# Channel-mixing stage reordered over the batches, and last dense stage, both with products in 16-bit halves

### Which function is being tuned?

```python
# end of layer 0: group norm, output projection, channel mixing
att = ((a4 - m) * jax.lax.rsqrt(var + EPS)).reshape(b, l, E) * gn_w + gn_b
x = x + att * g @ Wo.T
xn2 = _ln(x, ln2_w, ln2_b)
sx2 = _token_shift(xn2, state[:, i0])
xk = xn2 + sx2 * ffn_maa_k
xr = xn2 + sx2 * ffn_maa_r
rr = jax.nn.sigmoid(xr @ ffn_Wr.T)
kk = jnp.square(jax.nn.relu(xk @ ffn_Wk.T))
x = x + rr * (kk @ ffn_Wv.T)
...
# start of layer 1
Q = (hidden_states @ Wq.T)
...
# end of layer 3
attn_out = attn_out @ out_w + out_b + residual
out = rmsnorm(attn_out, postnorm_w)
out = jax.nn.gelu(out @ mlp_w1 + mlp_b1) @ mlp_w2 + mlp_b2
return out + residual
```

### What was edited?

Both stages hold each weight and each input of a dense product as two float16 tensors, a high half (rounded by ScalarE) and a low half (the remainder, by VectorE or GpSimd); weights are scaled by 32 first, and the drains divide by 32. Each float32 matmul becomes three float16 ones (high x high, high x low, low x high). The small products with mean matrices stay float32. In the channel mixing the list of products is reordered: the query product of batch b-1 stands in batch b, the out product of b+1 behind key of b, and value of b comes last. GpSimd takes over the group norm's elementwise work from batch 1 on, the squares of the keys and the query's low half; ScalarE takes the group norm's scale and offset. Key and value share one pair of halves (ms). In the last stage the weights come in nine pieces of 1 MB through two float32 buffers, and the MLP's hidden values are computed twice by ScalarE, in float32 and as the high half.

The core of the diff:

```diff
+WSCALE = 32.0
...
+class Halves:
...
+    def __init__(self, hi, lo):
+        self.hi, self.lo = hi, lo
+    def __getitem__(self, at):
+        return Halves(self.hi[at], self.lo[at])
+def split_pairs(pairs):
+    return [p for l, r in pairs for p in ((l.hi, r.hi), (l.hi, r.lo), (l.lo, r.hi))]
...
 def rwkv_outputs(nc, w, k):
...
-        W = {n: ph.sb(n, [P, C, E]) for n in ("Wo0", "ffn_Wk", "ffn_Wr", "ffn_Wv", "Wq1")}
...
+        W = {n: pair(n) for n in ("Wo0", "ffn_Wk", "ffn_Wr", "ffn_Wv", "Wq1")}
...
+        as_, ms, rs, xs, qs = (pair(n) for n in ("as", "ms", "rs", "xs", "qs"))
...
+        weights = [("Wo0", kk), ("ffn_Wk", dx), ("ffn_Wr", rr), ("ffn_Wv", oq), ("Wq1", rr)]
         def order():
             yield 0, "gmean", range(C)
             yield 0, "gstd", range(1)
             yield 0, "gspread", range(C)
+            yield 1, "gmean", range(C)
             yield 0, "out", range(C)
+            yield 1, "gstd", range(1)
+            yield 1, "gspread", range(C)
             yield 0, "mean", range(1)
             yield 0, "std", range(1)
-            yield 1, "gmean", range(C)
             for b in range(B):
-                more = b + 1 < B
                 yield b, "key", range(C)
-                if more:
-                    yield b + 1, "gstd", range(1)
-                yield b, "gate", range(C)
-                if more:
-                    yield b + 1, "gspread", range(C)
-                yield b, "value", range(C)
-                if more:
-                    yield b + 1, "out", range(C)
-                yield b, "query", range(0, 1)
-                if more:
-                    yield b + 1, "mean", range(1)
-                yield b, "query", range(1, 2)
-                if more:
-                    yield b + 1, "std", range(1)
-                yield b, "query", range(2, C)
                 if b + 2 < B:
                     yield b + 2, "gmean", range(C)
+                if b + 1 < B:
+                    yield b + 1, "out", range(C)
+                if b + 2 < B:
+                    yield b + 2, "gstd", range(1)
+                yield b, "gate", range(0, 2)
+                if b + 2 < B:
+                    yield b + 2, "gspread", range(C)
+                if b + 1 < B:
+                    yield b + 1, "mean", range(1)
+                yield b, "gate", range(2, C)
+                if b:
+                    yield b - 1, "query", range(0, 2)
+                if b + 1 < B:
+                    yield b + 1, "std", range(1)
+                if b:
+                    yield b - 1, "query", range(2, C)
+                yield b, "value", range(C)
+            yield B - 1, "query", range(0, 2)
+            yield B - 1, "query", range(2, C)
...
-                def load_weight(n):
-                    sp.dma_start(W[n][:], chunked(w[n])).then_inc(wloaded[n], 16)
+                def load_weight(j):
+                    sp.dma_start(weights[j][1][:], chunked(w[weights[j][0]])).then_inc(wloaded[j], 16)
...
+                sp.wait_ge(wlow, 3)
+                load_weight(4)
...
+                def project(weight, src, part):
                     for i in part:
-                        group([(W[weight][:, c, i * P:(i + 1) * P], src[:, c, 0:T]) for c in range(C)])
+                        group(split_pairs([(W[weight][:, c, i * P:(i + 1) * P], src[:, c, :]) for c in range(C)]))
...
                     elif what == "key":
-                        pe.wait_ge(mixed, C * (2 * b + 1))
-                        project(b, "ffn_Wk", mk, part)
+                        if b == 0:
+                            pe.wait_ge(wlow, 2)
+                        pe.wait_ge(mlow, C * (b + 1))
+                        project("ffn_Wk", ms, part)
...
                     elif what == "value":
-                        pe.wait_ge(relu2, b + 1)
-                        project(b, "ffn_Wv", kk, part)
+                        if b == 0:
+                            pe.wait_ge(wlow, 4)
+                        pe.wait_ge(klow, b + 1)
+                        project("ffn_Wv", ms, part)
...
+                def weight_high(j):
+                    act.wait_ge(wloaded[j], 16)
+                    nc.scalar.activation(W[weights[j][0]].hi[:], weights[j][1][:], ACT.Identity, scale=WSCALE).then_inc(whigh, 1)
...
+                def att_high(b):
+                    act.wait_ge(gated, b + 1)
                     if b:
-                        act.wait_ge(product, ends[b - 1, "std"])
-                    nc.scalar.activation(sq[:], att[b % 2][:], ACT.Square).then_inc(gsquared, 1)
+                        act.wait_ge(product, ends[b - 1, "out"])
+                    nc.scalar.activation(as_.hi[:], att[b % 2][:], ACT.Identity).then_inc(ahigh, 1)
+                def mix_high(b):
+                    if b:
+                        act.wait_ge(product, ends[b - 1, "value"])
+                    for c in range(C):
+                        act.wait_ge(mixed, C * b + c + 1)
+                        nc.scalar.activation(ms.hi[:, c, :], kk[:, c, :], ACT.Identity).then_inc(mhigh, 1)
...
+                def key_high(b):
+                    act.wait_ge(relu2, b + 1)
+                    nc.scalar.activation(ms.hi[:], kk[:], ACT.Identity).then_inc(khigh, 1)
+                def x_high(b):
+                    act.wait_ge(done, b + 1)
+                    nc.scalar.activation(xs.hi[:], x[b % 2][:], ACT.Identity).then_inc(xhigh, 1)
...
                         for c in part:
                             drain(g[:, c, :], ACT.Identity)
                         if b == 0:
-                            head_square(b)
+                            head_square(0)
+                        elif b == 1:
+                            att_high(0)
+                            weight_high(1)
+                            head_square(1)
...
+                        else:
+                            key_high(b - 2)
...
                     elif what == "out":
-                        if b:
-                            act.wait_ge(mixed, 2 * C * b)
                         for c in part:
-                            drain(o[:, c, :], ACT.Identity)
+                            drain(o[:, c, :], ACT.Identity, scale=1.0 / WSCALE)
+                        if 0 < b < B - 1:
+                            head_square(b + 1)
+                        elif b == B - 1:
+                            key_high(b - 1)
...
                         drain(mean[:], ACT.Identity)
                         act.wait_ge(centred, b + 1)
+                        act.wait_ge(product, ends[min(b + 1, B - 1), "gstd"])
                         nc.scalar.activation(sq[:], o[:], ACT.Square).then_inc(squared, 1)
...
                     elif what == "std":
                         drain(std[:], ACT.Sqrt, bias=k["eps5"][:])
+                        if b == 0:
+                            weight_high(4)
+                            att_high(1)
+                            mix_high(0)
+                            rmix_high(0)
+                        elif b == 1:
+                            att_high(2)
+                            mix_high(1)
                     elif what == "key":
+                        for c in part:
+                            drain(kk[:, c, :], ACT.Relu, scale=1.0 / WSCALE)
...
+                            x_high(b - 1)
+                        if b == B - 1:
+                            key_high(b)
                     elif what == "gate":
-                        if b:
+                        if b == 0:
+                            act.wait_ge(wlow, 5)
...
                         for c in part:
-                            drain(rr[:, c, :], ACT.Sigmoid)
+                            drain(rr[:, c, :], ACT.Sigmoid, scale=1.0 / WSCALE)
+                        if part.stop == C and b + 2 < B:
+                            affine(b + 2)
...
-                            drain(oq[:, c, :], ACT.Identity)
+                            drain(oq[:, c, :], ACT.Identity, scale=1.0 / WSCALE)
+                        if b + 1 < B:
+                            rmix_high(b + 1)
+                        if b == B - 1:
+                            x_high(b)
                     else:
                         act.wait_ge(done, b + 1)
                         for c in part:
-                            drain(oq[:, c, :], ACT.Identity, scale=32 ** -0.5)
...
-                            nc.scalar.activation(qhi[:], oq[:], ACT.Identity).then_inc(rounded, 1)
+                            nc.scalar.activation(qs.hi[:], oq[:], ACT.Identity).then_inc(qhigh, 1)
+                            if b + 3 < B:
+                                att_high(b + 3)
+                            if b + 2 < B:
+                                mix_high(b + 2)
+            @block.gpsimd
+            def _(pool):
+                def centre_heads(b):
+                    pool.wait_ge(drained, ends[b, "gmean"])
+                    nc.gpsimd.tensor_tensor(att[b % 2][:], att[b % 2][:], g[:], ALU.subtract).then_inc(gcentred, 1)
```

(220 more changed lines are left out.)

250 lines of the change are left out of this document (129 added, 121 removed).

### Where does the old version spend its time?

How to read it: one execution, slowest core, us unless ns; L and a number is a source line. 1 busy time by engine, 2 the same in 40 slices (tenths; PEclk the granted TensorE clock), 3 DMA queues, 4 the chain that set the end, 5 groups by cost and what they waited for, 6 DMA issues and landing times. The chain is left out here.

```text
span 5477.8 us, 72878 instructions
## 1 busy us (share of the span) xinstructions
PE 4942.8 (90%) x27730; PEld 1766.8 (32%) x27730; DVE 3608.1 (66%) x4571; ACT 2802.4 (51%) x5281; POOL 1984.6 (36%) x904
## 2 busy tenths in 40 slices
PE   5996998987797999997899999996999999987999
PEld 2432333433333233332222222222433333323444
DVE  5658999997453877761799999972567777731110
ACT  2433444443231466663588888882246666661111
POOL 0006576664000488882000000000048888880000
PEclk9997999998898899999999999998999999998999
DMA  3334434344111333314111111102442323102000
GB/s 106 129 121 125 117 98 111 115 111 123 48 62 48 75 76 67 67 45 136 39 35 32 31 33 35 33 21 90 121 107 57 78 58 74 46 21 102 23 23 16
DMA packets 472965, 391.46 MB, mean 71 GB/s; under 512 B 174799, under 2 KB 372276, under 8 KB 472072
## 3 DMA queue, kind: packets, MB, share of 16 engines
q1 hardware_dynamic: 472608, 386.74, 25.9%
HBM read 246.24 MB, written 139.34 MB: 70 GB/s over the span
## 5 line engine op out<-in xcount | busy, mean ns | idle before, releaser
L2749 DVE TENSOR_REDUCE att_part<-att_scores 128x2 f32<-128x802 f32 x1024 | 953.5, 987 | 108.4 <-PE att_scores L2588 96.7
L2722 ACT ACTIVATE att_prob<-att_lower 128x512 f32<-128x512 f32 (+1 forms) x1664 | 883.8, 597 | 128.6 <-PE att_lower L2602 107.5
L3519 DVE TENSOR_REDUCE att_part<-att_scores 128x1 f32<-128x423 f32 x1280 | 676.1, 590 | 240.4 <-PE att_scores L3250 240.2
L3503 POOL TENSOR_TENSOR att_acc<-att_acc,att_prob 128x1024 f32<-128x1024 f32 (+2 forms) x240 | 671.4, 2798 | 51.7 <-ACT att_prob L3463 22.7
L3463 ACT ACTIVATE att_prob<-att_lower 128x512 f32<-128x512 f32 (+1 forms) x1088 | 563.5, 602 | 243.1 <-PE att_lower L3262 241.2
L2325 DVE TENSOR_REDUCE att_part<-att_scores 128x1 f32<-128x401 f32 x1024 | 515.6, 567 | 162.5 <-PE att_scores L2139 162.4
L1319 POOL TENSOR_TENSOR scan_z<-scan_r,scan_states 128x512 f32<-128x512 f32 x256 | 469.8, 1840 | 358.5 <-DVE scan_states L1396 347.5
L2617 PE MATMUL att_lower<-att_prob,att_v 128*32 128x256 f32 (+1 forms) x6144 | 523.6, 413 | 19.7 <-issue 19.7
L2264 ACT ACTIVATE att_prob<-att_scores 128x512 f32<-128x512 f32 (+1 forms) x832 | 431.3, 602 | 196.0 <-PE att_scores L2151 195.9
L2305 POOL TENSOR_TENSOR att_acc<-att_acc,att_prob 128x1024 f32<-128x1024 f32 (+2 forms) x176 | 450.4, 2559 | 68.8 <-ACT att_prob L2264 56.6
L2736 POOL TENSOR_TENSOR att_out<-att_sums_sb,att_spread 128x512 f32<-128x512 f32 x32 | 40.7, 1273 | 1164.1 <-DMA att_spread<-recips 1164.1
(11 more groups left out here) (329 smaller groups left out, 7257.0 us busy)
## 6 DMA issues: line engine op xcount, KB each, us to landing
v<-scan_val SPq DMA_DIRECT2D x96, 256.0 KB, 2.3
att_v<-v SPq DMA_DIRECT2D x32, 768.0 KB
att_spread<-recips SPq DMA_DIRECT2D x64, 256.0 KB
mix_plane<-in_mask SPq DMA_DIRECT2D x16, 800.5 KB, 6.7
att_k<-k1hi SPq DMA_DIRECT2D x32, 400.2 KB
att_k<-k3hi SPq DMA_DIRECT2D x32, 400.2 KB
scan_x<-in_ctx_t SPq DMA_DIRECT2D x12, 1024.0 KB, 5.9
o<-att_out SPq DMA_DIRECT2D x32, 256.0 KB, 2.0
```

The costliest lines, as they stand in the source:

```text
L2722: nc.scalar.activation(prob[g % NP][0:kw(kt), h, :], scores2[0:kw(kt), n % RING2, :], ACT.Exp).then_inc(exped, 1)
L2749: nc.vector.reduce_max(part[q % 2][:, :, ec, piece], scores1[:, bank["unit", p], :, 0:PIECE], AX.X).then_inc(reduced, 1)
L3503: nc.gpsimd.tensor_tensor(acc[s % 2][0:kw(kt), heads], so_far[0:kw(kt), heads], prob[g % NP][0:kw(kt), heads], ALU.add).then_inc(padded, 1)
L3519: nc.vector.reduce_max(part[q % 2][:, hc, piece:piece + 1], scores1[:, bank["piece", p], 0:PIECE], AX.X).then_inc(reduced, 1)
```

### How fast was the old version?

| | us |
|---|---|
| time, median of 3 runs | 5487.51 (5485.98 to 5488.69) |
| profiled execution: own time | 5479.88 |
| profiled execution: span | 5477.8 |
| TensorE busy over the span | 4942.8 (90%) |
| VectorE busy over the span | 3608.1 (66%) |
| ScalarE busy over the span | 2802.4 (51%) |
| GpSimd busy over the span | 1984.6 (36%) |
| float32 matmul instructions of the channel mixing, first to last start | 1353.2 to 1757.0 |
| its key product, first and last matmul start | 1427.3, 1707.1 |
| its query product, first and last matmul start | 1487.5, 1757.0 |
| float32 matmul instructions of the MLP stage, first to last start | 4948.0 to 5467.6 |
| VectorE operation on 128x2048 float32 (add of the MLP's result) | 2.29 each |
| ScalarE square of 128x2048 float32 | 1.91 each |
| VectorE reciprocal of 128x512 float32 | 3.35 each |
| ScalarE drain of 128x512 | 0.60 (ffn), 0.69 (mlp) |

### What did the forecast say?

The prediction took TensorE to bound both stages once they run. From 5487.5 us it took 120 for the MLP and 32 for the channel mixing, giving 5335 us, 8 times in 10 between 5300 and 5378.

### What happened to the run time?

Run time went down by 2.5%.

The change takes 5350.0 us (median of 4 runs, 5347.0 to 5354.7) against 5486.7 us, a ratio of 0.9753 (95% interval 0.9736 to 0.9770): 137 us less. The profiled execution took 5354.71 us, its span 5352.7.

What follows compares the result with a forecast made beforehand.

Steps and rivals of the forecast that it cites:

- Last stage, forecast -120: MLP: 576 float32 products made as float16 save 128 us, less some 8 us exposed at the start; net -120.
- the saving per product: Dense products: two float32 instructions cost 0.87 us, three float16 matmuls 0.646 us, so each product saves 0.22 us.
- The start of the stage was over-priced: MLP start: rounding weight and input before the first product, then waits for pieces, exposes some 8 us.
- Channel mixing, forecast -32: Channel mixing: -42 us over three batches, start about 7 us longer, last batch gives back little; net -32.
- The three periods between key products: Channel mixing: 74 us per batch between keys against 88 before, so -42 us over three.
- 4 + 3 had a named cause: Channel mixing, per batch: about 4 us from key and value sharing ms, some 3 us of head squares behind out drains.
- The start of the stage was forecast 7 us longer: Channel mixing start, TensorE busy 34 of 80 us: grows by about 7 us with the halves in its serial chain.
- The end, forecast to give little: Channel mixing, last batch: value, x, its halves and query stand in series, so it gives back little.
- -42 and +7: Channel mixing: 42 us saved over three batches between keys, and about 7 us added at the start.
- The step that failed: Channel mixing: GpSimd's six operations of about 4.5 us each per batch stay below TensorE's 63 us.
- The head squares' wait: Channel mixing: the head squares wait some 3 us behind the out drains.
- key and value sharing one pair of halves: Channel mixing: the next key's halves can't be written until value has ended, exposing about 4 us a batch.
- The rival of the clock: Dense float16 streams granted clock 0.75 instead of 1.00: 579 us of matmuls grow by 193, to 5528 us; given little chance.

### Why was the prediction right in the whole and wrong in parts?

**The main cause.** The kernel got 137 us faster mainly because the last stage, where TensorE had waited 0.8 us in 486, makes each float32 product (two instructions, 0.86 us) as three float16 matmuls of 0.216 us. With the last stage changed alone the kernel took 5366.3 us against 5480.1, 114 of the 137 us. The channel mixing gave some 22. The forecast was 152 us less (5335 us), in two parts: 120 from the last stage, 32 from the channel mixing.

**Last stage, forecast -120, measured -114.** The mechanism (TensorE alone sets the pace) was right; the saving per product was too large: 0.224 us from 0.435 us per float32 instruction and 0.215 per float16 one. From the first w1 to the last w2 matmul lie 560 large products; they took 486.2 us before and 371.7 after, or 0.205 us less for each: 115 where the same 560 were forecast at 125. The float32 pace was too slow: in a stretch without a wait it was 145.00/338 = 0.429 us per instruction, 0.858 per product and not 0.870, since the group that was taken held the start at the slower clock (its longest matmul 1193 ns, that of the stage's other group 697). At 0.858 against 3 x 0.216 the 560 products would give 118. The rest went into one wait of 2.1 us and the start of w1 after 10.1 us of idling, where the first 12 matmuls stood 0.427 us apart, the level of 1.2 GHz, before the pace of 2.4 GHz. The start of the stage was over-priced by 2.5 us: 8 us for rounding and waits less 3.6 for the shorter out product, 1.9 measured (42.2 to 44.1 us from the first load to w1).

**Channel mixing, forecast -32, measured -23.** Two terms missed and partly cancelled, and the forecast of the periods came near by luck. The three periods between key products were forecast at 74 us each, 63 of TensorE's work and 11 of waits, of which 4 + 3 had a named cause. They came to 71.5 on average (214.5/3), 50 us less than before where 42 were forecast, but TensorE was busy 53.4, 63.6 and 55.8 us of them, 57.6 on average, and waited 13.9. Against the kernel before its work between the first and the fourth key product fell by 66 us (238.6 to 172.9) and its waits rose by 15 (26.2 to 41.6). Of the 66 us some 10 are not saved but moved: the new order of products puts one more query product, 16 x 3 x 0.216 = 10.4 us, behind the last key product. The start of the stage was forecast 7 us longer and came out 26.8 us longer. The end, forecast to give little, took 0.4 us more (65.0 to 65.4), with that query product in it. The terms as forecast, -42 and +7, make -35; 3 us of the -32 had no term of their own.

**The step that failed** was to count GpSimd as an engine of its own in the channel mixing: six operations of 4.5 us per batch, below TensorE's 63 us, hence free. While GpSimd works, VectorE's two-tensor operations and copies stand still: 1.23 us became 5.56, 0.17 became 4.00, 2.29 became 4.77 and 6.21. All four lie on chains from an out product to a key product; three of them (5.56, 4.00 and 4.77) are in the start of the stage, where they cost 10.7 of the 26.8 us. With three of GpSimd's operations cut to four columns the kernel took 5323.4 us (ratio 0.9712 against 0.9753), with the same three made in full by VectorE 5327.9 (0.9716): moving these three to GpSimd cost about 20 us, nearly as much as the stage gained. That GpSimd's own steps were waited for is not the reason: TensorE had no wait in the stage that ended with GpSimd, and ScalarE's rounding for the key, behind a wait of 2.62 us for GpSimd, waited 11.83 us for VectorE. The Trainium skill, in "SBUF — State Buffer", section "Who interferes with whom", says that a VectorE instruction with two SBUF inputs contends with a GpSimd instruction that reads SBUF, that copies and operations with scalars can as well where their operands allow it, and that whichever issues first blocks the other; these traces agree, with both orders: VectorE 6.21 us for 2.29 when GpSimd was first, GpSimd 5.70 for 3.60 when VectorE was 0.05 us ahead.

**TensorE alone does not bound the channel mixing after the change.** With two of three float16 products left out, TensorE was busy 123 us less in the stage and the time fell by 46 us only. Of its 41.6 us of waits between the first and the fourth key product, 28.0 stood ahead of the keys, 8.7 ahead of the layer norm's mean products and 5.0 behind the head squares. The head squares' wait was sized well, 2.5 us a batch against 3. The 4 us for key and value sharing one pair of halves (the next key's halves can't be written until value has ended) were not: the wait ahead of the fourth key product was 5.7 us, but it ended with VectorE's mixing, begun at 1667.79 us, when the value product had just ended (1656.79 + 48 x 0.216 = 1667.2); four scaled copies ahead of it had taken 5.92 us instead of 2.30 beside GpSimd's low half of the query. So the pair's own cost did not show, though only some 0.6 us lie between the two, and separate pairs were not tried.

**The rival of the clock did not come.** By it dense float16 matmuls would be granted a clock of 0.75 and the kernel would take 5528 us. They ran at a granted clock of 1.00 (5060 to 5150 us), as float32 had. What remained of it is small: after their waits of 5.7 to 12.0 us the key products start at the slower level, with 7 to 11 matmuls 0.43 us apart instead of 0.22, so at most 11 x 0.21 = 2.3 us each.

**Still open.** Of the start's 26.8 us, 10.7 are blocking on the way from out to key and another 2.2 ahead of out (4.53 us for the low half of the attention output instead of 2.29). The wait of ScalarE for the last small load showed as 5.2 us at the first drain, but issuing these loads first moved the key product by 3.1 us and the time not measurably (5348.2): in its trace the next period was 3.1 us longer, with TensorE at a granted clock of 0.86 instead of 0.90. The rest, some 9 us, is the rounding and remainders of input and weights in series; that is read from the timeline and wasn't tried by itself. Nor were the new order of products and the float16 halves of the channel mixing tried apart, so what each gave of the 22 us isn't known.

### What carries over to other kernels?

Before work is moved to GpSimd to relieve VectorE, look at what VectorE does in the same microseconds: two-tensor operations and copies on a critical chain lose all that is left of the GpSimd operation when they start behind it, and 2.3 us on VectorE can be cheaper than 4.5 us on the "idle" engine. Where TensorE never waits, three 16-bit halves products for one float32 product are worth what the two paces say, here 0.21 of 0.86 us; where it waits for a chain, much of that saving turns into waiting. Take a pace from a stretch without waits or slow clock, not from a group's busy time over its count.

### What was not expected of the hardware?

What an operation of VectorE loses does not depend on its own size: a copy of 128x4 took 4.00 us beside a 4.50 us GpSimd operation, and 2.58 and 1.62 us where it started with 2.55 and 1.59 us of such an operation left. Four scaled copies of 128x512 with per-partition constants, 2.30 us together, took 5.92 us beside GpSimd's low half of the attention output, nearly all of it in the first (4.17 instead of 0.55), while the reciprocal of 128x512 took 3.35 us beside any of them:

```profile
1597.42 5.92 DVE L972 TENSOR_SCALAR ffn_xn<-ffn_o,ffn_ln_w,ffn_ln_b 128x512 f32<-128x512 f32 x4
```

The losses go both ways in turn: GpSimd's low half of the attention output began at 1595.20 us, beside a VectorE product that had begun at 1591.99, and took 6.11 us instead of 4.06, 3.92 of them after that product had ended (1597.39). The first scaled copy, begun at 1597.42, ended 0.28 us after GpSimd.
